# Last segment sum of a graph network: who issues the load of x + h, and what the small loads wait for

**Profiler page.** One profiled execution on the slowest core, in us unless ns is written; L12 is line 12 of the kernel. 1 busy time (PEld: TensorE's weight loads), 2 busy tenths in 40 slices (PEclk: granted clock), 3 DMA queues, 4 the chain that ended last, 5 costly groups with the idle time before them and its releaser, 6 DMA issues. The chain is left out here.

```text
span 5925.2 us, 145760 instructions
## 1 busy us (share of the span) xinstructions
PE 4637.1 (78%) x27401; PEld 3513.3 (59%) x27402; DVE 3621.2 (61%) x11379; ACT 2216.1 (37%) x6147; POOL 3469.0 (59%) x3449
## 2 busy tenths in 40 slices
PE   8449999999999799999999888888888400476766
PEld 2124444444444688888888788888888300355555
DVE  8836666666667466666666566665555688433333
ACT  0024444444444355555555444444444444100000
POOL 0015555555555677777777677777777200466665
PEclk9756666666666899999999999999999755555666
DMA  9954444444444688887777677876666798655555
GB/s 388 429 196 139 139 141 138 141 140 137 139 145 139 180 230 230 228 234 234 230 232 233 184 182 182 185 180 182 181 184 180 193 252 250 161 133 136 132 136 132
DMA packets 1270498, 1127.06 MB, mean 190 GB/s; under 512 B 201532, under 2 KB 1194534, under 8 KB 1262120
## 3 DMA queue, kind: packets, MB, share of 16 engines
q1 hardware_dynamic: 958440, 757.25, 41.4%
q0 software_dynamic: 122112, 277.60, 18.6%
q10 hardware_dynamic: 189904, 91.77, 5.6%
HBM read 581.29 MB, written 545.84 MB: 190 GB/s over the span
## 5 line engine op out<-in xcount | busy, mean ns | idle before, releaser
L868 POOL DMA_INDIRECT l_nbr<-t,l_rec x2080 | 2018.8, 971 | 669.5 <-issue 574.9
L712 POOL DMA_INDIRECT he<-rec_d,pos x392 | 462.8, 1181 | 918.6 <-ACT rec_d L597 814.1
L1252 POOL DMA_INDIRECT sp_nbr<-h_tab,sp_meta x560 | 528.7, 944 | 736.8 <-DMA sp_meta<-he 586.7
L1313 PE MATMUL sp_ps<-sp_xh,ident 128*128 x1120 | 392.6, 450 | 678.6 <-DMA sp_nbr<-h_tab,sp_meta 559.3
L890 DVE TENSOR_TENSOR l_nbr<-l_nbr,l_rec 128x256 f32<-128x256 f32 x1040 | 437.6, 421 | 530.3 <-DMA l_nbr<-t,l_rec 528.8
L954 PE MATMUL l_s_ps<-l_oh,l_msg 128*128 128x128 f32 x4160 | 654.4, 280 | 99.0 <-ACT l_msg L1010 96.9
L1313 PEld LDWEIGHTS sp_ps<-sp_xh,ident 128*128 128x128 f32 x1120 | 262.8, 291 | 788.8 <-issue 787.2
L944 PE MATMUL l_pre_ps<-l_own,l_oht 128*128 128x128 f32 x4160 | 695.9, 290 | 4.2 <-DMA l_own<-t 4.2
L1010 ACT ACTIVATE l_msg<-l_pre 128x256 f32<-128x256 f32 x1040 | 434.3, 418 | 566.9 <-DVE l_pre L899 548.0
L899 DVE TENSOR_TENSOR l_pre<-l_pre_ps,l_nbr 128x256 f32<-128x256 f32 x1040 | 437.2, 420 | 342.0 <-PE l_pre_ps L944 331.5
L954 PEld LDWEIGHTS l_s_ps<-l_oh,l_msg 128*128 128x128 f32 x4160 | 551.2, 193 | 126.4 <-ACT l_msg L1010 123.0
(11 more groups left out here) (246 smaller groups left out, 9325.2 us busy)
## 6 DMA issues: line engine op xcount, KB each, us to landing
l_rec<-he SPq DMA_DIRECT2D x520, 264.0 KB
he<-wide SPq DMA_DIRECT2D x65, 2080.0 KB, 48.0
l_own<-t SPq DMA_DIRECT2D x1040, 128.0 KB
t<-l_res SPq DMA_DIRECT2D x520, 192.0 KB
t<-t_sb SPq DMA_DIRECT2D x98, 768.0 KB, 4.0
sp_xh<-xh_tab SPq DMA_DIRECT2D x71, 512.0 KB, 4.7
out<-sp_acc ACTq DMA_DIRECT2D x544, 64.0 KB
l_nbr<-t,l_rec POOLq DMA_INDIRECT x2080
```

The source lines that it names most:

```text
L712: pool.indirect_dma_start(he[:, :], bass.IndirectOffsetOnAxis(ap=pos[s][:, t:t + 1], axis=0), rec_d[s][:, t, :], None).then_inc(sd_out[s], 16)
L868: pool.indirect_dma_start(nbr[:, c, :], None, t_in[0:NP, :].rearrange("r (a f) -> (r a) f", f=P), bass.IndirectOffsetOnAxis(ap=rec[:, c, m ...
L1252: pool.indirect_dma_start(nbr[:, j, :], None, h_tab[:, :], bass.IndirectOffsetOnAxis(ap=meta[:, j, 3:4].bitcast(I32), axis=0)).then_inc(nb ...
L1313: nc.tensor.matmul(bank(j), g["ident"][:, :], xh[:, bass.ds(slot, 1), :].rearrange("p a f -> p (a f)"), start=True, stop=False)
```

**Timings so far.**

- median of 3 runs: 5908.61 us (5903.42 to 5918.01)
- profiled execution: 5926.95 us, span 5925.2 us
- last stage: from about 5083 us to the end of the span
- spans, x + h loads in the stage: 560, 70
- granted TensorE clock in the stage: 0.59 to 0.62
- GpSimd's gathers in the stage: 528.7 us busy, 944 ns each
- TensorE's products in the stage: 392.6 and 326.5 us busy
- one add of VectorE to the running sum: 347 ns

**Computes.**

```python
h = relu(layernorm(x))
x = x + gnn(h, edges, edge_attr)      # two message passing layers, the stages before
h = relu(layernorm(x))
agg = segment_sum(h[src], dst, 50000) # 50000 edges, dst is sorted
x = x + (h + agg)
```

**Modification.** The load of x + h is issued by ScalarE's program, at the start of each turn and ahead of the turn's stores. The small loads wait for `summed` (TensorE's second product of the slot's last span) in place of `added` (VectorE's add of that span). `summed` starts at eight.

```diff
         @block.sync
         def _(sp):
-            def load_own(k):
-                block_at = sp.value_load(g["sblock"][0:1, bass.ds(k, 1)], min_val=0, max_val=NS)
-                sp.wait_ge(xh_in, k * 16)
-                sp.nop(nofuse=True)
-                sp.dma_start(xh[:, bass.ds((k % 4) * SL, SL), :],
-                             xh_tab[bass.ds(block_at * P, SL * P), :].rearrange("(t p) f -> p t f", p=P)).then_inc(xh_in, 16)
-
             def body(k, first):
...
                         if not first:
-                            sp.wait_ge(added, k * SL + (j + i + 1 - SL))
+                            sp.wait_ge(summed, k * SL + (j + i + 1))
                             sp.nop(nofuse=True)
...
-                    if j == 0:
-                        load_own(k + 1)
...
             turns = act.value_load(g["turns2"][0:1, 1:2], min_val=2, max_val=SPANS // SL)
 
+            def load_own(k):
+                block_at = act.value_load(g["sblock"][0:1, bass.ds(k, 1)], min_val=0, max_val=NS)
+                act.wait_ge(xh_in, k * 16)
+                act.nop(nofuse=True)
+                act.dma_start(xh[:, bass.ds((k % 4) * SL, SL), :],
+                              xh_tab[bass.ds(block_at * P, SL * P), :].rearrange("(t p) f -> p t f", p=P)).then_inc(xh_in, 16)
+
             def body(k, first, to, rows):
+                load_own(k + 1)
                 for j in range(0, SL, 2):
```

**After the run.** New time over old: 0.9945, so faster.

The kernel takes 5876.64 us (median of 4 runs, 5870.06 to 5892.42); the kernel before takes 5911.98 us beside it. The ratio is 0.9945, with a 95% interval of 0.9921 to 0.9969, a gain of 35 us. The prediction was 5870 us.

The account below looks back on a forecast made before the run. The prediction took sequencer issuing to bound the last stage, SyncE before and ScalarE after: from 11.81 to 11.25 us a turn, 0.56 us x 70 = 39 us gained, so 5870 us, with 8 chances in 10 between 5805 and 5915 us.

Parts of the forecast that it names:

- ScalarE becomes the limit: Last stage: eight stores at 9.5 us plus the load at 1.57 us make ScalarE's turn 11.1 us, 11.25 us with waits.
- SyncE's own time before: Last stage: SyncE's issuing takes 11.2 us of the 11.81 us turn, the rest waits for the add; without the load 9.6 us.
- the earlier wait: SyncE's small loads, last stage: its waits end earlier, by the add's 0.35 us and what stands before it.
- The load as one that comes in time: x + h load, issued a turn ahead: ScalarE's lateness costs only its own period plus 0.1 to 0.2 us of waits.
- its way to a slower kernel: ScalarE's load holds back stores, TensorE starts late for x + h: 12.0 us a turn, 5922 us; chance of slower 0.12.
- The small loads behind 512 KB: SyncE's queue: small loads no longer stand behind 512 KB, which helps GpSimd but not a stage that ScalarE bounds.
- If ScalarE were quick enough: Last stage, ScalarE's floor lower than read: GpSimd and TensorE bound a turn at about 10.5 us, time near 5817 us.

**Why the prediction was right in its size, and where it missed.**

**The main cause.** In the last stage a turn of eight spans is as long as the issuing of the busiest sequencer. Before, that was SyncE, with eight small loads and the 512 KB load of x + h; a turn took 11.81 us. After, it is ScalarE, with eight stores and the same load: 11.28 us. The bottleneck moved to an engine that is only slightly faster at it, and the kernel gained 35 us of 5912 us (ratio 0.9945, 0.9921 to 0.9969). In the traces the last stage alone, from the first load of x + h to the end, went from 843.4 to 798.6 us. With two register reads more per turn on ScalarE, which move no data by DMA, the kernel took 5940.34 us, 64 us more than the 5876.64 us of the change, the turn went to 12.3 us and the stage to 872.9 us. With the same two reads on SyncE, which waited 1.1 us a turn, the kernel took 5881.16 us and the stage 805.5 us.

**ScalarE becomes the limit: right.** The prediction added up 9.5 us for eight stores and 1.57 us for the load, 11.1 us, and with some waits 11.25 us a turn and 39 us of gain. The trace has 11.2 us for ScalarE without a wait, and 11.28 us over the stage with the start of the first turn in it, which is 37 us. The sum came out by errors that cancel. It left out the end of the loop, which costs ScalarE 0.3 us a turn; it had the load a little too dear, at 1.57 us for 1.5 us, and the stores at 9.5 us for 9.4 us; and it allowed 0.1 to 0.2 us for waits that weren't there.

**SyncE's own time before: mis-sized.** The prediction had 11.2 us of issuing and 0.6 us of waits for the add. With the wait for TensorE's product alone, and the load still on SyncE, SyncE waited 2.9 us in 720 us and still needed 11.5 us a turn; the kernel took 5898.35 us, 23 us less than before. In the kernel before, SyncE waited 18.8 us in 800 us. So issuing was 11.5 us, and the waits 0.3 us. The term that was missing is again the end of the loop: the prediction took the 1.53 us from pair to pair for every such step, but the one from a turn's last pair to the next turn's first takes 1.8 us. So SyncE without the load needs 9.9 us a turn (11.5 less 1.6), as much as GpSimd, and not 9.6 us.

**The two parts of the change don't add.** The prediction said that the earlier wait shortens SyncE's waits, and gave that no price of its own. With the load moved and the old wait kept, the kernel took 5870.13 us (ratio 0.9914, 0.9895 to 0.9933), no slower than with both. The earlier wait is worth 23 us while SyncE is the limit (15 us by the stage in its trace), and the runs show no gain from it afterwards.

**The load as one that comes in time: wrong, at no cost.** The prediction counted on the load being issued a turn ahead, so that ScalarE's lateness would cost no more than its own period. The period was right and that reason wasn't: TensorE waited 237.8 us for x + h in 59 waits. ScalarE is so late with its stores that TensorE is through with a turn when ScalarE starts on that turn's stores and issues the load ahead of them: the last product of one turn ended at 5494.08 us, and the load that the next one needs was issued at 5493.82 us. The prediction named such waits as its way to a slower kernel, at 12.0 us a turn. They aren't one: with the load issued a turn earlier these waits vanished, VectorE waited 267.0 us for free sums in their place, and the kernel took 5874.75 us. The step that failed in that rival is that a wait of TensorE was priced as if it set the pace. Behind such a wait TensorE ran its eight spans from 5498.73 to 5505.48 us, 6.75 us of a turn of 11.2 us, and caught up.

**The small loads behind 512 KB.** The prediction held that GpSimd would be helped when they no longer shared the queue. GpSimd's waits for them fell from 135.5 to 97.2 us in 750 us (in 720 us from 128.5 to 95.9 us). But with the load still on SyncE and only the other wait they were 84.8 us in 720 us, so the shared queue isn't shown to be the cause.

**If ScalarE were quick enough.** The prediction gave 10.5 us a turn and 5817 us for that case. With the x + h load left out of the loop (so that old values are added) the kernel took 5814.19 us, at 10.0 us a turn. That the time agrees is luck: the turn was 0.5 us shorter than forecast, and the kernel before took 5930.28 us beside this run, 22 us more than the 5908.61 us that the prediction started from. The limit there is GpSimd's gathers, eight of which need 9.9 us, with SyncE hardly behind (0.7 us of waits in 720 us), and not TensorE, though it was granted only 0.59 of its clock: it was busy for 585 of the 720 us.

**Balancing the issuers.** The Trainium skill, Perfetto Trace Analysis, under "DMA Optimizations", says that balancing transfers over the engines that can issue them may help when generating descriptors is the bottleneck. The runs agree with the direction: taking one of SyncE's nine transfers a turn from it gained 0.6%. The same page of the Trainium skill, under "What 'DMA-bound' means", tells a DMA sequencer that binds by a track of solid DMA slices. Here the measurement says otherwise: ScalarE's nine DMA instructions take 8 x 0.34 + 0.41 = 3.1 us of 11.2 us, and it binds all the same. Reads of registers, address arithmetic, the loop's branch and the steps between them fill the rest.

**What to carry to other kernels.**

Count the issuing of each sequencer per turn, with its register reads and address arithmetic, and with the step across the end of the loop, from the spacing of DMA starts in a stretch where nothing is awaited; the slices of the DMA instructions alone show less than a third of it. Before a transfer moves from one issuing engine to another, make the same sum for the engine that takes it: here 11.5 us of issuing and 0.3 us of waits became 11.2 us, and that was the gain. To tell a late transfer from a saturated issuer, move the transfer earlier (nothing happens) or add a register read (the time follows, if that engine sets the pace).

**What the runs showed of the hardware.**

A register read of ScalarE's sequencer and the arithmetic behind it are not small. Two reads per turn made the turn about 1.1 us longer (12.31 and 12.25 us for 11.22 and 11.19 us). The row of the read in the changed kernel (ns):

```profile
L1317 ACTq TENSOR_LOAD <-sblock x70: 273/304/482, 5092.9 to 5873.2; - x70
L1317 ACTq FUSED_REGOPS  x70: 147/152/157, 5093.2 to 5873.5; - x70
```

The granted TensorE clock went its own way. Windows of 720 us (busy us and count of TensorE's products, its weight loads, VectorE, ScalarE and GpSimd; then the clock, the DMA share and GB/s) of the changed kernel, and under it of the one with two reads on SyncE:

```profile
5120.00:5840.00 720.00, 432.30 (x2082) 387.75 (x2082) 296.87 (x1041) 0.00 (x0) 490.50 (x520) 0.73 0.57 142
```

```profile
5120.00:5840.00 720.00, 516.88 (x2042) 422.95 (x2041) 293.96 (x1022) 0.00 (x0) 481.97 (x511) 0.60 0.57 141
```

With nearly the same pace the clock was 0.73 in the one, where TensorE idles some 4 us and then runs eight spans in a row, and 0.60 in the other. In the changed kernel TensorE came out of 4.66 us without a product at the lower of its levels (1.2 GHz; 0.52 granted from 5498.7 to 5502.2 us) and, after 3.5 us of products without a gap, went on at the higher (2.4 GHz; 1.00 from 5502.2 to 5505.5 us). It did not do so each time: a turn later, behind 4.4 us without a product and 3.3 us of products at 0.50, the next 3.3 us were granted 0.62. The times were 5876.64 and 5881.16 us, with ScalarE's turn at 11.2 to 11.3 us in both. The stage of the second was 7 us longer, but SyncE's two reads are as good a reason for that as the clock. So no run here shows that the higher clock is worth anything where a sequencer sets the pace.

The rows of the windows in the changed kernel:

```profile
5493.80:5498.70 4.90, 0.28 (x3) 0.08 (x1) 0.85 (x4) 0.00 (x0) 2.83 (x4) 0.99 0.71 187
5498.70:5502.20 3.50, 3.47 (x16) 3.42 (x16) 1.45 (x6) 0.00 (x0) 2.27 (x3) 0.52 0.39 97
5502.20:5505.50 3.30, 2.78 (x18) 2.08 (x16) 2.53 (x10) 0.00 (x0) 2.45 (x3) 1.00 0.45 101
5505.50:5509.90 4.40, 0.00 (x0) 0.00 (x0) 0.66 (x2) 0.00 (x0) 2.83 (x3) 0.88 0.76 197
5509.90:5513.20 3.30, 3.28 (x15) 3.29 (x16) 1.28 (x5) 0.00 (x0) 2.05 (x3) 0.50 0.43 109
5513.20:5516.50 3.30, 3.30 (x19) 3.09 (x17) 2.19 (x9) 0.00 (x0) 2.56 (x3) 0.62 0.51 111
```
